# Alternating rope projections, rotary k rows issued by GpSimd, and a moved statistics step in an eight-core audio tower

## The chip, the cores and the metric

One Trainium2 chip, 8 cores. Each core runs the same program on its own 16 of the 128 sequences; nothing is exchanged between cores. The metric is the device time of the slowest core in microseconds (us). Engines are named as in the profile: PE (TensorE, with PEld its weight loader), DVE (VectorE), ACT (ScalarE), POOL (GpSimd), SP (SyncE, which here only issues DMAs). A "q" behind an engine's name is its queue of issues.

## The reference

Three layers over x (128 sequences, 125 frames, 40 features):

```python
h = _L0_tok_ref(x, ...)                          # 5-frame windows, linear to 128, relu, batch statistics
h = h + _L0_attn_ref(_layernorm(h), ...)         # latent attention (MLA) with rope, causal
h = h + _L0_ffn_ref(_layernorm(h), ...)          # 8 experts, each attention + MLP, top-2 gate

cq = layernorm(x @ W_dq, q_ln_g, q_ln_b)
Qr = apply_rope(cq @ W_qr)                       # q side: from the latent, 64 wide
Kr = apply_rope(x @ W_kr)                        # k side: from x, 128 wide
q, k = concat([Q, Qr]), concat([K, Kr])          # 16 + 2 columns per head
scores = einsum(q, k) * scale                    # causal softmax, times v, times W_o

# expert e, and the weighted sum over experts
h = gelu(gelu(x @ W1.T + bf1) @ W2.T + bf2)
y_e = _layernorm(x + h, g2, be2)
out = sum_e gated_e * y_e
```

`apply_rope` multiplies by a cosine and adds a rotated copy times a sine, so each side needs two projections: one of the columns and one of the columns with neighbours swapped.

## The kernel before

A core holds its 16 sequences as four groups of four (`NQ = 4`, `G = 4`; 121 tokens each, `C = 484` columns for a group). A prologue computes the batch statistics over all 32 groups of the batch and the MLA layer of group 0. Then comes one turn per group. A turn goes through 8 experts by 4 sequences of attention, steps written (e, b) below, and then through the 8 experts' MLPs. In the first three turns (`ahead`) the MLA layer of the next group n is woven into the same steps, and its four MLA attention steps (unit 0) follow the last expert's (unit 8) directly. All of it is written out by hand, engine by engine, with semaphores; each engine executes its own list in order, so what stands behind a wait waits too.

Attention scores are bf16 products of numbers split into three bf16 parts (top, mid, low). `q_part` and `k_part` hold the parts, and six DMAs per side stack pairs of parts (`PAIRS`) into `q_stack` and `k_stack`, 96 rows per head. Of each there are two, one for odd and one for even units. The MLA unit has 12 more rows, the rotary rows: `r_part[0..2]` hold the three parts of the rotated q side (partitions 0 to 15) and k side (partitions 32 to 47), and six DMAs per side bring them to rows 96 to 107 of stack 0. Only matmuls of the MLA unit contract over 108 rows.

The order around the change, in a turn with `ahead`:

- PE, step (5,2): `a_rope` (line 574) projects `cqT` (64 rows) and `x0T` (128 rows) into PSUM banks 6 and 4, the q side to partitions 0 to 31 and the k side to 32 to 63. An f32 matmul runs in two passes. Step (5,3) ends with the signal on which SP's stacks of unit 8 wait.
- DVE, ACT and POOL, steps (5,3) to (6,0): rotation (`a_rotate`, lines 1208 to 1212), then the three parts (lines 891, 1218, 896, 1460).
- SP: `stack_up` (line 356) of unit 8, then `stack_rotary` (line 369) of the next group, then `stack_up` of its units 0, 1 and 2. All stack DMAs of the turns are issued by SP, each with a semaphore.
- POOL: at (6,2) four additions for the next residual (`xbo`, line 1505); at (7,1) the power -1/2 (line 1449) that gives the reciprocal standard deviations for expert seven's first norm, which DVE uses at (7,2) (`z_tok`, line 1140).
- PE, step (7,3): before it the first score matmuls of unit 0 (`score_max`, line 451) wait for both stacks and the rotary rows.

The end of the last turn: per expert PE transposes y (line 522), DVE takes statistics (lines 1126, 1131, 1135), POOL the power, DVE centres and scales by g2 (line 1395), multiplies the reciprocal deviation by the gate's share (line 1402) and adds to `acc` (line 1405), which SP sends in two halves.

Of the kernel before, what the change touches and what calls it, by code (L numbers as in the profile page):

```python
# [89 lines left out]
def build_program(nc, args, x_dram, out):  # L90

    with ExitStack() as ctx:
# [98 lines left out]
        rotary_in = Signal("rotary_in", 2 * 16 * len(PAIRS))  # L191
# [126 lines left out]
        def _(sp):  # L318
# [40 lines left out]
            def stack_rotary(n):  # L359

                sp.wait_ge(b_done.sem, b_done.at(n, -STEPS + G))
                sp.nop(nofuse=True)
                for part, ready in enumerate((r_top, r_mid, r_low)):
                    sp.wait_ge(ready.sem, ready.at(n, 1))
                    sp.nop(nofuse=True)
                    for side, stack in enumerate((q_stack[0], k_stack[0])[:1 if n == 0 else 2]):
                        for i, pair in enumerate(PAIRS):
                            if pair[side] == part:
                                sp.dma_start(stack[STACK + i:STACK_R:len(PAIRS), :],  # L369
                                             r_part[part][side * HP:side * HP + ROPE, :]).then_inc(rotary_in.sem, 16)  # L370
# [36 lines left out]
        def _(pe):  # L407
# [33 lines left out]
            def score_max(q, unit, b, step):  # L441

                par, mla, n = parity(unit), unit == 0, rows_of(unit)
                if b == 0:
                    pe.wait_ge(q_in[par].sem, q_in[par].at(q, stack_count(unit)))
                    pe.wait_ge(k_in[par].sem, k_in[par].at(q, stack_count(unit)))
                    if mla:
                        pe.wait_ge(rotary_in.sem, rotary_in.at(q, rotary_in.n))
                pe.wait_ge(max_done.sem, max_done.at(q, step))
# [118 lines left out]
            def a_rope(n):  # L568

                pe.wait_ge(catT_out.sem, catT_out.at(n, 1))  # L570
                pe.nop(nofuse=True)
                for k, src, rows in ((0, cqT, QP), (1, x0T, D)):
                    for i in range(2):
                        m = pe.matmul(psum[HP * k:HP * (k + 1), 6 - 2 * i, 0:C],
                                      c_["mla_rope"][0:rows, (2 * k + i) * HP:(2 * k + i + 1) * HP], src[0:rows, :],
                                      start=True, stop=True, skip_group_check=True)
                m.then_inc(rope_proj.sem, 1)
# [252 lines left out]
        def _(act):  # L830
# [56 lines left out]
            def r_tops(n):  # L887

                act.wait_ge(rotary_done.sem, rotary_done.at(n, 1))
                act.wait_ge(rotary_in.sem, rotary_in.at(n, 0))  # L890
                act.activation(r_part[0][0:2 * HP, :], rotary[0:2 * HP, :], ACT.Copy).then_inc(r_top.sem, 1)
# [55 lines left out]
            def stack_rotary_k(part):  # L947
# [3 lines left out]
                for i, pair in enumerate(PAIRS):  # L951
                    if pair[1] == part:
                        act.dma_start(k_stack[0][STACK + i:STACK_R:len(PAIRS), :],
                                      r_part[part][HP:HP + ROPE, :]).then_inc(rotary_in.sem, 16)
# [136 lines left out]
        def _(dve):  # L1091
# [176 lines left out]
            def turn(q, ahead):  # L1268
# [115 lines left out]
                def second_norm(e):  # L1384
# [4 lines left out]
                               (stats2_done, aggr2_done, veps2_done, rstd2_done))  # L1389
                    g2 = wslice("g2_rows", e)[0:T]  # L1390
# [8 lines left out]
                def second_norm_out(e):  # L1399

                    dve.wait_ge(rstd2_done.sem, rstd2_done.at(q, e + 1))
                    dve.tensor_tensor(rg[0:T, :], rstd[0:T, :], v3(gated)[:, :, e], ALU.mult).then_inc(rg_done.sem, 1)
                    dve.wait_ge(rg_done.sem, rg_done.at(q, e + 1))
# [5 lines left out]
                    ins.then_inc(acc_done.sem, 1)  # L1409

# [14 lines left out]
                if not ahead:  # L1425
                    second_norm_out(E - 2)
# [3 lines left out]
                second_norm(E - 1)  # L1430
                if ahead:
# [6 lines left out]
        def _(pool):  # L1438
# [18 lines left out]
            def r_lows(n):  # L1457
# [3 lines left out]
                                   ALU.subtract).then_inc(r_low.sem, 1)  # L1461

# [12 lines left out]
            def turn(q, ahead):  # L1475
# [4 lines left out]
                def more(e, b):  # L1480
# [16 lines left out]
                    if e < E and b == 2:  # L1497
# [8 lines left out]
                        ins.then_inc(xbo_done.sem, 1)  # L1506
                    if ahead and (e, b) in ((0, 3), (2, 3), (3, 3)):
# [105 lines left out]
```

## Time and profile before

| | us |
|---|---|
| median of 3 runs (lowest, highest) | 916.09 (914.5, 917.0) |
| the profiled execution, device time | 913.73 |
| its span on the slowest core, core 2 | 911.1 |
| spans of the 8 cores | 905.6 to 911.1 |

| engine of core 2 | busy us | share |
|---|---|---|
| PE | 869.3 | 95% |
| DVE | 544.6 | 60% |
| ACT | 526.5 | 58% |
| POOL | 293.9 | 32% |

The span runs from the first to the last instruction of one core; the device time has 2.6 us more around it. A busy share near 95% on PE says that its work is most of the time, and that gains are to be had where PE waits or runs at a lower clock, or by less PE work. The chain that ended last gives PE 77% of the span and SP's queue 8%.

### The profile page before, as it was taken

To read this page: it belongs to the slowest core of one execution; us is meant where nothing else is said; L and a number is where in the kernel's file an instruction comes from. 1 tells how busy PE (TensorE), PEld (TensorE's weight loads), DVE (VectorE), ACT (ScalarE), POOL (GpSimd) and SP (SyncE) were. 2 spreads that over 40 slices of the span, in tenths; PEclk is the share of its full clock that TensorE was granted. 3 is DMA by queue.
4 is the path that set the end of the run, shared out by engine and by line. 5 is a ranking of instruction groups with operands and counts; after the bars stand their busy time and mean duration, and the time that the engine had idled before them with its cause. 6 is when DMAs were issued, how large, how long until landed. Compare 5 with 4: busy or idle time off the path is not lost.

```text
span 910.7 us, 25495 instructions; the slowest of 8 cores (905.6 to 911.1 us)
## 1 busy us (share of the span) xinstructions
PE 869.3 (95%) x10112; PEld 622.7 (68%) x10112; DVE 544.6 (60%) x1625; ACT 526.5 (58%) x958; POOL 293.9 (32%) x355
## 2 busy tenths in 40 slices
PE   7997879999999999999999999999999999999996
PEld 3454667887885558887875468887865478888552
DVE  3443325875653687875636688766536778566357
ACT  2432237776745566766554667676455676765642
POOL 0002013564310244553401355545101445451111
PEclk9999898999999999999999999999999999999998
DMA  6892323343410133434300324342200333431000
GB/s 151 196 301 81 70 66 96 105 122 80 107 37 1 28 103 79 115 91 109 94 3 0 82 62 119 88 128 74 70 1 13 79 90 97 126 93 51 1 0 11
DMA packets 70931, 73.36 MB, mean 81 GB/s; under 512 B 8214, under 2 KB 67862, under 8 KB 70558
## 3 DMA queue, kind: packets, MB, share of 16 engines
q1 hardware_dynamic: 68690, 70.03, 29.3%
q10 hardware_dynamic: 2124, 1.72, 0.8%
q8 instruction: 80, 1.31, 0.6%
q14 instruction: 37, 0.30, 0.1%
HBM read 16.45 MB, written 0.99 MB: 19 GB/s over the span
## 4 chain that ended last, share of the span: by engine, by line
PE 77%; SPq 8%; DVE 6%; ACT 3%; issue 3%; DMA 2%; ACTq 1%; POOL 1%; POOLq 0%; DVEq 0%
PE psum L754 11%; PE psum L499 11%; PE psum L810 11%; PE psum L451 6%; PE psum L413 6%; PE psum L527 6%; PE psum L468 5%; PE psum L478 5%; SPq L356 5%; PE psum L508 3%; SPq L369 2%; PE psum L540 2%; PE psum L514 2%; PE psum L522 2%; DVE neg_max L1151 2%
## 5 line engine op out<-in xcount | busy, mean ns | idle before, releaser
L852 ACT ACTIVATE probs<-psum 121x484 f32<-121x484 f32 x288 | 151.6, 574 | 92.8 <-PE psum L478 92.1
L1151 DVE TENSOR_REDUCE neg_max<-psum 121x8 bf16<-121x968 f32 x144 | 167.4, 1163 | 58.7 <-PE psum L451 37.8
L1449 POOL TENSOR_TENSOR rstd<-veps,minus_half 121x4 f32<-121x4 f32 x64 | 64.6, 1009 | 271.7 <-DVE veps L1135 271.7
L1061 ACT ACTIVATE h1T<-psum,ecols 128x484 f32<-128x484 f32 x128 | 83.9, 663 | 87.4 <-PE psum L754 82.9
L810 PE MATMUL psum<-h1T,w 128*128 128x484 f32 x256 | 123.6, 569 | 0.0
L754 PE MATMUL psum<-x1T,w 128*128 128x484 f32 x256 | 123.4, 571 | 0.0
L468 PE MATMUL psum<-q_stack,k_stack 96*121 96x121 bf16 (+1 forms) x1152 | 113.5, 222 | 0.0
L478 PE MATMUL psum<-ident_b,neg_max 121*121 121x121 bf16 x1152 | 112.5, 220 | 0.8 <-DVE neg_max L1151 0.8
L451 PEld LDWEIGHTS psum<-k_stack,q_stack 96*121 96x121 bf16 (+1 forms) x1152 | 82.7, 138 | 41.5 <-issue 22.8
L451 PE MATMUL psum<-k_stack,q_stack 96*121 96x121 bf16 (+1 forms) x1152 | 91.7, 223 | 15.2 <-DMA k_stack<-k_part 6.6
L478 PEld LDWEIGHTS psum<-ident_b,neg_max 121*121 121x121 bf16 x1152 | 91.2, 137 | 3.5 <-DVE neg_max L1151 1.1
L468 PEld LDWEIGHTS psum<-q_stack,k_stack 96*121 96x121 bf16 (+1 forms) x1152 | 90.4, 138 | 3.5 <-issue 1.6
L499 PE MATMUL psum<-probs,v_one 121*32 121x121 f32 x2304 | 89.8, 273 | 0.6 <-issue 0.2
L499 PE MATMUL psum<-probs,ones 121*32 121x121 f32 x2304 | 86.3, 266 | 0.0
L754 PEld LDWEIGHTS psum<-x1T,w 128*128 128x128 f32 x256 | 48.2, 190 | 53.8 <-issue 53.1
L810 PEld LDWEIGHTS psum<-h1T,w 128*128 128x128 f32 x256 | 45.9, 190 | 40.2 <-issue 39.8
L300 POOL TENSOR_TENSOR q_left<-q_left,q_part 128x484 f32<-128x484 f32 x36 | 39.7, 1103 | 89.9 <-ACT q_part L878 89.9
L1163 DVE TENSOR_TENSOR h1T<-psum,recip 128x242 f32<-128x242 f32 x64 | 26.2, 409 | 65.4 <-ACT recip L865 65.4
L499 PEld LDWEIGHTS psum<-probs,ones 121*32 121x32 f32 x2304 | 63.6, 109 | 0.0
L1126 DVE BATCH_NORM_STATS2 st<-psum 121x6 f32<-121x128 f32 x128 | 28.5, 285 | 57.5 <-PE psum L522 57.5
L499 PEld LDWEIGHTS psum<-probs,v_one 121*32 121x32 f32 x2304 | 53.2, 110 | 10.5 <-issue 1.7
L1505 POOL TENSOR_TENSOR xbo<-x_tok,bo_rows 121x128 f32<-121x128 f32 x128 | 57.1, 476 | 10.0 <-DVE z_tok L1140 10.0
(143 smaller groups left out, 1360.3 us busy)
## 6 DMA issues: line engine op xcount, KB each, us to landing
q_stack<-q_part SPq DMA_DIRECT2D x216, 121.0 KB, 2.4
k_stack<-k_part SPq DMA_DIRECT2D x204, 121.0 KB, 2.4
x1T<-in_x SPq DMA_DIRECT2D x15, 468.8 KB, 4.7
w<-in_w SPq DMA_DIRECT2D x2, 2048.0 KB, 15.4
k_stack<-k_part ACTq DMA_DIRECT2D x12, 121.0 KB, 3.1
out<-acc SPq DMA_DIRECT2D x3, 242.0 KB
wo<-in_wo SPq DMA_DIRECT2D x1, 512.0 KB, 5.5
bo_rows<-in_bo_rows SPq DMA_DIRECT2D x1, 512.0 KB, 6.9
```

Of the source, the lines that this page charges most:

```text
L413: m = pe.matmul(bank(g % SETS), c_["conv_w"][0:n * D_IN, j * D:(j + 1) * D], x[0:n * D_IN, first_seq:first_seq + G, shift:shift + T], star ...
L451: m = pe.matmul(psum[0:T, h // HG, (h % HG) * T:(h % HG + 1) * T], head(q_stack[par], h, b, n), head(k_stack[par], h, b, n), start=h % HG ...
L468: pe.matmul(at[:, h * T:(h + 1) * T], head(k_stack[par], half * HG + h, b, n), head(q_stack[par], half * HG + h, b, n), start=h == 0, stop ...
L478: m = pe.matmul(at[:, h * T:(h + 1) * T], neg_max[b % 2][0:T, half * HG + h:half * HG + h + 1].to_broadcast([T, T]), ident_b[0:T, 0:T], st ...
L499: m = pe.matmul(psum[HP * j:HP * (j + 1), 7, col_at:col_at + T], of, probs[b % 2][0:T, h * T:(h + 1) * T], start=g == 0, stop=g == 1, skip ...
L754: pe.matmul(bank(c), const["w1"][:, e * F + c * D:e * F + (c + 1) * D], x1T[:, e * C:(e + 1) * C], start=True, stop=True).then_inc(up_done ...
L810: m = pe.matmul(bank(4 + e % 2), const["w2"][:, e * F + c * D:e * F + (c + 1) * D], h1T[:, c * C:(c + 1) * C], start=c == 0, stop=c == FC - 1)
L852: act.activation(probs[b % 2][0:T, half * C:(half + 1) * C], psum[0:T, 2 + half, 0:C], ACT.Exp, scale=MLA_SCALE if unit == 0 else EXP_SCAL ...
L1061: act.activation(h1T[:, c * C:(c + 1) * C], bank(c), ACT.Gelu, bias=ecol(f"bf1_{c}", e)).then_inc(gelu1_done.sem, 1)
L1151: dve.tensor_reduce(neg_max[b % 2][0:T, :].rearrange("p (a h) -> p a h", a=2), psum[0:T, 0:2, 0:C].rearrange("p a (h k) -> p a h k", h=HG) ...
L1449: pool.tensor_tensor(dst[0:T, 0:m], src[0:T, 0:m], minus_half[0:T, 0:m], ALU.pow).then_inc(rstd_sig.sem, 1)
L1505: ins = pool.tensor_tensor(tok(xbo, i), tok(x_tok, i), wslice("bo_rows", e)[0:T], ALU.add)
```

## The change

Three independent edits.

1. `a_rope` takes its four matmuls in another order: first projection of the q side, first of the k side, second of the q side, second of the k side. The matmuls themselves are the same.
2. In the three turns that prepare a next group, the six rotary DMAs of the k side are issued by POOL instead of SP, at step (6,3), after POOL's additions. They signal a semaphore of their own (`later_rotary_k`; the first group's, issued by ACT as before, `first_rotary_k`), on which PE waits before the MLA scores and ACT before it writes the next rotary part.
3. In the last turn, DVE's order at the end is: gate scale of expert seven, statistics of expert eight, additions of expert seven, centring of expert eight. Before, the additions of expert seven stood ahead of the statistics.

```diff
@@ sp: stack_rotary
-                    for side, stack in enumerate((q_stack[0], k_stack[0])[:1 if n == 0 else 2]):
-                        for i, pair in enumerate(PAIRS):
-                            if pair[side] == part:
-                                sp.dma_start(stack[STACK + i:STACK_R:len(PAIRS), :],
-                                             r_part[part][side * HP:side * HP + ROPE, :]).then_inc(rotary_in.sem, 16)
+                    for i, pair in enumerate(PAIRS):
+                        if pair[0] == part:
+                            sp.dma_start(q_stack[0][STACK + i:STACK_R:len(PAIRS), :],
+                                         r_part[part][0:ROPE, :]).then_inc(rotary_in.sem, 16)
@@ pe: score_max
                         pe.wait_ge(rotary_in.sem, rotary_in.at(q, rotary_in.n))
+                        if q == 0:
+                            pe.wait_ge(first_rotary_k, 16 * len(PAIRS))
+                        else:
+                            pe.wait_ge(later_rotary_k, 16 * len(PAIRS) * q)
@@ pe: a_rope
-                for k, src, rows in ((0, cqT, QP), (1, x0T, D)):
-                    for i in range(2):
+                for i in range(2):
+                    for k, src, rows in ((0, cqT, QP), (1, x0T, D)):
@@ dve: the end of a turn
                 if not ahead:
-                    second_norm_out(E - 2)
+                    second_scale(E - 2)
+                    dve.wait_ge(rg_done.sem, rg_done.at(q, E - 1))
+                    second_stats(E - 1)
+                    second_add(E - 2)
+                    second_centre(E - 1)
                 if ahead:
                     row_max(n, 1, 0, G)
                     second_norm_out(E - 2)
-                second_norm(E - 1)
-                if ahead:
+                    second_norm(E - 1)
                     row_max(n, 1, 1, G + 1)
                 second_norm_out(E - 1)
@@ pool
+            def rotary_k(n):
+
+                pool.wait_ge(b_done.sem, b_done.at(n, -STEPS + G))
+                pool.wait_ge(r_low.sem, r_low.at(n, 1))
+                for part in range(3):
+                    for i, pair in enumerate(PAIRS):
+                        if pair[1] == part:
+                            pool.dma_start(k_stack[0][STACK + i:STACK_R:len(PAIRS), :],
+                                           r_part[part][HP:HP + ROPE, :]).then_inc(later_rotary_k, 16)
...
+                    if ahead and (e, b) == (6, 3):
+                        rotary_k(n)
```

`second_stats`, `second_centre`, `second_scale` and `second_add` are the two halves of `second_norm` and of `second_norm_out`, which call them in the old order elsewhere.

PE around the rope projections of a turn (y is `cqT`, 64 rows; x0T has 128 rows; the line numbers of the changed kernel are 4 higher). Before:

```order
L499 MATMUL psum<-probs,v_one 32x121 x8
L499 MATMUL psum<-probs,ones 32x121 x8
L574 MATMUL psum<-y,mla_rope 32x484 x2
L574 MATMUL psum<-x0T,mla_rope 32x484 x2
L451 MATMUL psum<-k_stack,q_stack 121x121 x8
L468 MATMUL psum<-q_stack,k_stack 121x121 x4
```

Now:

```order
L503 MATMUL psum<-probs,v_one 32x121 x8
L503 MATMUL psum<-probs,ones 32x121 x8
L578 MATMUL psum<-y,mla_rope 32x484
L578 MATMUL psum<-x0T,mla_rope 32x484
L578 MATMUL psum<-y,mla_rope 32x484
L578 MATMUL psum<-x0T,mla_rope 32x484
L455 MATMUL psum<-k_stack,q_stack 121x121 x8
L472 MATMUL psum<-q_stack,k_stack 121x121 x4
```

The sources alternate; between them the input goes from y to x0T or back three times instead of once.

SP from the last stack of unit 8 to the MLA unit's stacks of the next group (part numbers 0, 1, 2 are top, mid and low). Before:

```order
L356 DMA k_stack1<-k_part12 16x8x484
L369 DMA q_stack0<-r_part0 2x8x484 x3
L369 DMA k_stack0<-r_part0 2x8x484 x3
L369 DMA q_stack0<-r_part1 2x8x484 x2
L369 DMA k_stack0<-r_part1 2x8x484 x2
L369 DMA q_stack0<-r_part2 2x8x484
L369 DMA k_stack0<-r_part2 2x8x484
L356 DMA q_stack0<-q_part00 16x8x484 x3
L356 DMA k_stack0<-k_part00 16x8x484 x3
```

Now, and behind it POOL around its new issues, from step (6,0) to (7,1):

```order
L357 DMA k_stack1<-k_part12 16x8x484
L369 DMA q_stack0<-r_part0 2x8x484 x3
L369 DMA q_stack0<-r_part1 2x8x484 x2
L369 DMA q_stack0<-r_part2 2x8x484
L357 DMA q_stack0<-q_part00 16x8x484 x3
L357 DMA k_stack0<-k_part00 16x8x484 x3
```

```order
L1488 TENSOR_TENSOR r_part2<-rotary_left,r_part1 64x484
L301 TENSOR_TENSOR q_left<-q_left,q_part00 128x484
L301 TENSOR_TENSOR k_left<-k_left,k_part00 128x484
L1477 TENSOR_TENSOR rstd<-veps,minus_half 121x4
L309 TENSOR_TENSOR q_part02<-q_left,q_part01 128x484
L309 TENSOR_TENSOR k_part02<-k_left,k_part01 128x484
L1543 TENSOR_TENSOR xbo<-x_tok,bo_rows 121x128 x4
L1498 DMA k_stack0<-r_part0 2x8x484 x3
L1498 DMA k_stack0<-r_part1 2x8x484 x2
L1498 DMA k_stack0<-r_part2 2x8x484
L1477 TENSOR_TENSOR rstd<-veps,minus_half 121x4
```

Six issues leave SP's list ahead of the MLA stacks; they stand on POOL between the additions and the power of step (7,1).

DVE at the end of the program (yT1 is written for expert eight; acc and s_tok rows are the additions and the centring). Before:

```order
L1421 TENSOR_TENSOR yT1<-y2,x1T 128x484
L1402 TENSOR_TENSOR rg<-rstd,gated 121x4
L1405 SCALAR_TENSOR_TENSOR acc<-s_tok,rg,acc 121x128 x4
L1126 BN_STATS st6<-psum 121x6 x4
L1131 BN_AGGR mv<-st6 121x2 x4
L1135 TENSOR_SCALAR veps<-mv 121x4
L1395 SCALAR_TENSOR_TENSOR s_tok<-psum,mv,g2_rows 121x128 x4
L1402 TENSOR_TENSOR rg<-rstd,gated 121x4
```

Now:

```order
L1446 TENSOR_TENSOR yT1<-y2,x1T 128x484
L1419 TENSOR_TENSOR rg<-rstd,gated 121x4
L1134 BN_STATS st6<-psum 121x6 x4
L1139 BN_AGGR mv<-st6 121x2 x4
L1143 TENSOR_SCALAR veps<-mv 121x4
L1425 SCALAR_TENSOR_TENSOR acc<-s_tok,rg,acc 121x128 x4
L1407 SCALAR_TENSOR_TENSOR s_tok<-psum,mv,g2_rows 121x128 x4
L1419 TENSOR_TENSOR rg<-rstd,gated 121x4
```

The four additions moved from ahead of the statistics to between them and the centring.

## Rows read from the trace of the kernel before

**Rows 1.** Chain that ended last, first turn (start us, us, what)

```profile
222.63 3.48 PE psum L574 x8
...
252.75 2.28 DMA k_stack<-k_part
```

**Rows 2.** Timeline of SP, first turn (start us, us, engine line op out<-in xcount)

```profile
236.50 2.01 SPq L369 DMA_DIRECT2D q_stack<-r_part  x3
...
244.65 1.93 SPq L356 DMA_DIRECT2D q_stack<-q_part  x3
...
252.75 0.55 SPq L356 DMA_DIRECT2D k_stack<-k_part  x1
```

**Rows 3.** Timeline of PE at unit 0's first scores, three turns [idle before <-releaser]

```profile
255.12 0.63 PE L451 MATMUL psum<-k_stack,q_stack 108*121 108x121 bf16 x8 [1.34 <-DMA k_stack<-k_part]
...
258.43 0.61 PE L451 MATMUL psum<-k_stack,q_stack 108*121 108x121 bf16 x8
...
451.34 0.64 PE L451 MATMUL psum<-k_stack,q_stack 108*121 108x121 bf16 x8 [1.15 <-DMA k_stack<-k_part]
...
648.69 0.85 PE L451 MATMUL psum<-k_stack,q_stack 108*121 108x121 bf16 x8 [2.34 <-DMA k_stack<-k_part]
...
653.55 0.61 PE L451 MATMUL psum<-k_stack,q_stack 108*121 108x121 bf16 x8
```

**Rows 4.** Two stretches behind those waits: us, PE busy (x), PEclk, DMA share, GB/s

```profile
255.20:258.40 3.20, 3.20 (x62) 1.00 0.00 0
648.90:652.20 3.30, 3.30 (x34) 0.51 0.02 5
```

**Rows 5.** Instructions on k_stack: xcount, duration ns min/median/max, first and last start

```profile
L356 SPq DMA_DIRECT2D k_stack<-k_part x204: 546/598/1893, 137.3 to 824.7; - x102
L369 SPq DMA_DIRECT2D k_stack<-r_part x18: 609/609/610, 238.5 to 636.6; - x18
...
L953 ACTq DMA_DIRECT2D k_stack<-r_part x6: 620/629/1252, 88.7 to 94.9; - x6
```

**Rows 6.** Timeline of DVE, first turn, steps (7,2) and (7,3)

```profile
255.02 1.11 DVE L1140 TENSOR_SCALAR z_tok<-s_tok,mv,rstd 121x128 f32<-121x128 f32 x4
256.21 1.17 DVE L1151 TENSOR_REDUCE neg_max<-psum 121x8 bf16<-121x968 f32 x1
```

**Rows 7.** Timeline of POOL, first turn, steps (6,2) and (7,1)

```profile
243.55 1.69 POOL L1505 TENSOR_TENSOR xbo<-x_tok,bo_rows 121x128 f32<-121x128 f32 x4
252.99 1.01 POOL L1449 TENSOR_TENSOR rstd<-veps,minus_half 121x4 f32<-121x4 f32 x1 [7.75 <-DVE veps L1135]
```

**Rows 8.** Timeline of PE's weight loader in the rope projections, first turn

```profile
223.40 0.11 PEld L574 LDWEIGHTS psum<-y,mla_rope 64*32 64x32 f32 x1 [0.30 <-issue]
224.29 0.14 PEld L574 LDWEIGHTS psum<-x0T,mla_rope 128*32 128x32 f32 x2 [0.79 <-issue]
224.73 0.11 PEld L574 LDWEIGHTS psum<-x0T,mla_rope 128*32 128x32 f32 x1 [0.30 <-issue]
```

**Rows 9.** Timeline of PE, context matmuls of one step, first turn

```profile
230.41 0.62 PE L499 MATMUL psum<-probs,v_one 121*32 121x121 f32 x16
```

**Rows 10.** Timeline of all engines at the end of the program

```profile
903.15 0.16 DVE L1402 TENSOR_TENSOR rg<-rstd,gated 121x4 f32<-121x4 f32 x1
...
903.29 0.70 PE L522 MATMUL psum<-ident,yT 128*121 128x128 f32 x4 [1.64 <-DVE yT L1421]
903.35 1.14 DVE L1405 SCALAR_TENSOR_TENSOR acc<-s_tok,rg,acc 121x128 f32<-121x128 f32 x4
904.40 0.88 DVE L1126 BATCH_NORM_STATS2 st<-psum 121x6 f32<-121x128 f32 x4
...
905.88 1.12 DVE L1395 SCALAR_TENSOR_TENSOR s_tok<-psum,mv,g_rows 121x128 f32<-121x128 f32 x4
906.05 1.01 POOL L1449 TENSOR_TENSOR rstd<-veps,minus_half 121x4 f32<-121x4 f32 x1 [3.33 <-DVE veps L1135]
907.09 0.17 DVE L1402 TENSOR_TENSOR rg<-rstd,gated 121x4 f32<-121x4 f32 x1
```

More of the change, by code:

```diff
@@ L188, in build_program @@
         first_x = [ctx.enter_context(nc.semaphore(f"first_x{i}")) for i in range(X_GROUPS)]
-        rotary_in = Signal("rotary_in", 2 * 16 * len(PAIRS))
+        rotary_in = Signal("rotary_in", 16 * len(PAIRS))
+        first_rotary_k, later_rotary_k = (ctx.enter_context(nc.semaphore(n)) for n in ("first_rotary_k", "later_rotary_k"))
         (hbn_done, h_out, hbnT_done, z0_done, z0T_done, x0T_done,
@@ L890, in r_tops @@
                 act.wait_ge(rotary_in.sem, rotary_in.at(n, 0))
+                if n == 1:
+                    act.wait_ge(first_rotary_k, 16 * len(PAIRS))
+                elif n > 1:
+                    act.wait_ge(later_rotary_k, 16 * len(PAIRS) * (n - 1))
                 act.activation(r_part[0][0:2 * HP, :], rotary[0:2 * HP, :], ACT.Copy).then_inc(r_top.sem, 1)
@@ L953, in stack_rotary_k @@
                         act.dma_start(k_stack[0][STACK + i:STACK_R:len(PAIRS), :],
-                                      r_part[part][HP:HP + ROPE, :]).then_inc(rotary_in.sem, 16)
+                                      r_part[part][HP:HP + ROPE, :]).then_inc(first_rotary_k, 16)
             def first():
@@ L1382, in turn, with second_stats @@
                     first_norm_out(E - 1)
-                def second_norm(e):
+                def second_stats(e):
                     i = 7 - e % 2
@@ L1389, in second_norm, with second_centre @@
                                (stats2_done, aggr2_done, veps2_done, rstd2_done))
+                def second_centre(e):
+                    i = 7 - e % 2
                     g2 = wslice("g2_rows", e)[0:T]
@@ L1397, in second_norm, with second_scale, second_add @@
                     ins.then_inc(w_done.sem, 1)
-                def second_norm_out(e):
+                def second_norm(e):
+                    second_stats(e)
+                    second_centre(e)
+                def second_scale(e):
                     dve.wait_ge(rstd2_done.sem, rstd2_done.at(q, e + 1))
                     dve.tensor_tensor(rg[0:T, :], rstd[0:T, :], v3(gated)[:, :, e], ALU.mult).then_inc(rg_done.sem, 1)
+                def second_add(e):
                     dve.wait_ge(rg_done.sem, rg_done.at(q, e + 1))
@@ L1409, in second_norm_out @@
                     ins.then_inc(acc_done.sem, 1)
+                def second_norm_out(e):
+                    second_scale(e)
+                    second_add(e)
                 for e in range(E):
```

## The prediction

> **What bounds the kernel now.** I read the chain of work that ended last first, then the timelines of the queue and the engine it names. Through the attention steps the chain is TensorE back to back, the rope projections with 3.48 us among it, and near the end of a turn it leaves TensorE for SP's queue and one transfer of 2.28 us [rows 1]. SP's timeline shows why: its twelve rotary issues take from 236.50 to 244.65, 8.15 us, and only behind them come the twelve stacks of the MLA unit, the last issued at 252.75 [rows 2]. TensorE's timeline shows what that costs: the first score matmul on 108 rows (the MLA unit, the only one with rotary rows) waits 1.34, 1.15 and 2.34 us in the three turns that prepare a next group, each time for a stack transfer [rows 3]. The reader should see a second cost there. After the first gap TensorE went on at a granted clock of 1.00 (2.4 GHz); after the gap of 2.34 us it ran 3.3 us at 0.51 (1.2 GHz) [rows 4]. From the first to the second score matmul group of that unit it took 258.43 - 255.12 = 3.31 us in the first turn and 653.55 - 648.69 = 4.86 in the third [rows 3], so the low clock cost 1.55 us. Stall and clock together: 1.34 + 1.15 + 2.34 + 1.55 = 6.4 us that a timely stack would give back.
>
> **Part 1, the rotary k side on POOL.** SP loses 6 of 12 rotary issues per turn, half of 8.15 us, 4.1. Its last stack landed at 252.75 + 2.28 = 255.03 [rows 1]; 4.1 earlier is 250.9. TensorE would arrive by itself at 255.12 - 1.34 = 253.78, so SP has 2.8 us to spare, more than any of the three gaps.
>
> What can be late next is POOL. It issues at step (6,3), behind the four xbo additions that end at 243.55 + 1.69 = 245.24, and in front of its next power, which starts at 252.99 because it waits for DVE [rows 7]. So six issues and the last landing have 253.78 - 245.24 = 8.5 us. The trace has no DMA issued by POOL. From below I bound one issue by SP's for the same transfer, 0.61 us, from above by the longest stack issue, 1.89; ACT's six issues of these transfers took 0.62 to 1.25 [rows 5]. Between those ends I take the nearest POOL row: its power on 4 columns takes 1.01 us, hardly more work than starting an instruction [rows 7]. With 1.0 us each and SP's 2.28 us from issue to landing, the sixth lands 5 x 1.0 + 2.3 = 7.3 us after 245.24, in time by 1.2. The limit is (8.5 - 2.3) / 5 = 1.24 us per issue. The power behind them is untouched up to 7.75 / 6 = 1.29 us per issue, and the z_tok standardisation that it feeds up to 1.46, since that starts 1.02 us after the power could end [rows 6, 7]. The Trainium skill (DMA: Bandwidth & Descriptors, Latency and other measured facts) puts the first byte of a GpSimd DMA at about 1 us where SP's and ACT's queues need about 0.6; no run here shows the former, and by it the six would also be in time.
>
> With the gap closed the next releaser is close: z_tok ends at 256.13, the row maximum behind it takes 1.17, to 257.3 [rows 6], and TensorE would ask for it at 258.43 - 1.34 = 257.1. I leave 0.2 us per turn, 0.6 in all. The waits that are added: TensorE's on the k rows stands where it waits for the stacks already, with all its work behind it; POOL's on r_low (its own subtraction at step (6,0)) and on b_done (scores of the MLA unit, done before the turn began) are met long before, and behind them stands only the power; ACT's on the k rows comes a turn later, on transfers long landed. Part 1: -6.4 + 0.6 = -5.8 us.
>
> **Part 2, the alternation.** Four projections of two passes each; those from cqT contract over 64 rows, those from x0T over 128. Each writes 32 partitions, the first kind 0 to 31, the second 32 to 63. Inside one kind the weight loader idles 0.30 us and loads for 0.11, a step of 0.41 per pass, ahead of the matmul that needs it; at the one crossing of before, from cqT to x0T, it sat idle for 0.79 us, and the next load came at 224.29, 0.89 after the load at 223.40, where two steps are 0.81; the step behind it is 0.44 [rows 8]. That crossing already goes from one output group to the other, and nothing overlapped. Other matmuls do overlap: sixteen passes of the context matmul, all over 121 rows, in four output groups, fit in 0.62 us [rows 9]. So I read the crossing as a change of shape that empties the array. The change has three crossings where there was one: two more at 0.08 + 0.03 us, 0.22 per group of sequences. The first group's projection is on the chain and so are those of the three turns (TensorE has no idle time around them, and SP's first release for unit 8 lies right behind): 4 x 0.22 = +0.9 us. Two rules of the Trainium skill pull against each other here. "TensorE: Matmul & The Clock Gate" (Part 3: Packing small matmuls) says that outputs in distinct groups of 32 columns run at the same time; "TensorEngine Tiling (Array Packing)" (Tiling Modes) says that a change of the tile's shape drains the array. By the second the sum stands, by the first alone it would be 7.8 us lower; the crossing in the trace sides with the second.
>
> **Part 3, the end.** Before, the four acc additions of expert seven run from 903.35, under the transposes of expert eight, which start at 903.29 and take 0.70, to 903.99; the statistics begin at 904.40, the power at 906.05, and while it runs DVE centres, from 905.88 to 907.00, so the scale starts at 907.09, bound by the power and by DVE within 0.1 [rows 10]. Now DVE does nothing from 903.31 (end of the scale of expert seven) until the transposes arrive, some 0.04 after 903.99. The statistics begin 0.37 earlier, the power ends at 906.05 + 1.01 - 0.37 = 906.69, but the additions (1.14) and the centring (1.12) now both stand behind the statistics: 904.03 + 1.48 (statistics to centring before, 905.88 - 904.40) + 1.14 + 1.12 = 907.8, less some 0.1 that DVE's instructions overlap. The scale starts at about 907.7 instead of 907.09: +0.6 us. The additions had cover; it is given away for a power that was hidden already.
>
> **The sum.** -5.8 + 0.9 + 0.6 = -4.3 us. The profiled execution took 913.73 us, so 909.4; the median of the three runs is 916.09, 2.4 above it, and I forecast against that: 911.8. Faster or slower means 0.3% here, 2.7 us, about what a measurement of this kernel can tell from none.
>
> **The rivals.**
> - The output groups overlap after all. Then each group's projections take half of 3.48, 1.74 less instead of 0.22 more: 4 x 1.96 = 7.8, giving 904.0. For it: the sixteen passes; against: the crossing, which is the same pair of operands. 5%.
> - POOL is late by less than the old gaps. At 1.5 us per issue the sixth lands at 5 x 1.5 + 2.3 = 9.8, 1.3 us late in each turn; the 0.6 of DVE is then hidden: -4.3 + 3.9 - 0.6 = -1.0, 915.1. For it: ACT's longest issue, 1.25; against: its usual 0.63. 15%.
> - POOL is the new bound. At the upper end, 1.89, the sixth lands at 11.7, TensorE stalls 3.2 us in all three turns and, since a gap of 2.34 halved the clock, loses 1.55 us each time: 3 x 4.75 - 6.4 + 0.9 + 0.6 = +9.4, 925.5. It decides from the stall at which the clock falls, between 1.34 and 2.34 us, that is 1.5 to 1.7 us per issue. For it: POOL runs instructions of 1.0 to 1.1 us for little work, DVE is busy beside it, and nothing in the trace prices the issue; against: it needs over twice SP's price. The Trainium skill (SBUF — State Buffer, Who interferes with whom) knows a way there, DVE instructions that keep GpSimd from writing its descriptors; DVE's work in that stretch reads mostly PSUM, and no row here shows such a stall. 14%.
> - The gap closes, but something behind it (the row maximum, ACT's exponentials) takes back most: half of part 1, about 914.7. 9%.
>
> **How the numbers follow.** The forecast keeps 57%, its own range 909.5 to 913.5 (0 to 0.5 us per turn for DVE, the gaps of other cores and runs). Faster by over 0.3%: 53 of these 57 and the overlap's 5, 0.58. Within: the small lateness, the 9% and 4 of the forecast, and 1 of the bound, 0.29. Slower: 0.13. The range over all, 908.3 to 917.5, leaves out the overlap and the upper end of the late POOL.
>
> **What would show it.** Right: no idle time before the 108-row score matmuls beyond 0.3 us, granted clock 1.00 behind them in all turns, rotary k issues on POOL of about 1 us, done before 252; the projections 3.7 us with three idle stretches of the weight loader; the last scale 0.6 us later after the transposes. Wrong: a wait of TensorE for k_stack<-r_part, a power at (7,1) that waits for POOL itself, projections near 1.8 us, or a shorter end.

## The result, and the profile after

The changed kernel took 911.38 us (median of five runs, 909.75 to 912.41), beside 916.09 of the kernel before in the same session (914.38 to 917.59): ratio 0.9955, 95% interval 0.9939 to 0.9971, that is 4.1 us less, 2.7 to 5.6. The forecast was 911.8. On the chips of the experiments many executions ran with one die at a lower clock; all times below are of executions without that, and readings over cores leave out those cores.

The profiled execution is that of core 6, the slowest, with a span of 908.2 us; its eight cores lie between 905.2 and 908.2, where those of before lay between 905.6 and 911.1. The lines of PE are four higher than before (L451 is now L455, L574 is L578), DVE's and POOL's by up to 38.

First SP's queue, first turn; it answers to [rows 2]:

```profile
238.11 4.07 SPq L369 DMA_DIRECT2D q_stack<-r_part  x6
243.71 1.90 SPq L357 DMA_DIRECT2D q_stack<-q_part  x3
...
251.92 0.55 SPq L357 DMA_DIRECT2D k_stack<-k_part  x1
```

Six rotary issues in 4.07 us, where twelve took 8.15. Between 242.2 and 243.7 SP now stands idle: the stack that unit 0's rows go into is read until then by the score matmuls of unit 7, and SP waits for the last of them. The chain of the same turn shows it, and how late the last stack still lands:

```profile
243.35 0.24 PE psum L482 x4
243.71 0.61 SPq L357
...
251.92 4.33 DMA k_stack<-k_part
256.35 0.64 PE psum L455 x8
```

In all 24 turns (eight cores, three turns each) SP stands idle there for 0.98 to 1.96 us, where it was 0.16 before. Its last stack is issued 3.5 us ahead of TensorE's question (the end of its own work before those scores) in the mean, after 1.0: that is 2.5 us of relief, not the 4.1 that the six issues took. In the first and third turns it also takes longer from issue to landing (3.7 and 3.3 us in the mean, after 2.3), so that there it lands within 0.8 us of the question on all cores. Then POOL's timeline of the same turn, with the six that were moved; it answers to [rows 7]:

```profile
245.21 1.69 POOL L1543 TENSOR_TENSOR xbo<-x_tok,bo_rows 121x128 f32<-121x128 f32 x4
246.84 3.52 POOL L1498 DMA_DIRECT2D k_stack<-r_part  x6
254.66 1.03 POOL L1477 TENSOR_TENSOR rstd<-veps,minus_half 121x4 f32<-121x4 f32 x1 [4.29 <-DVE veps L1143]
```

The power behind the issues still waits 4.29 us for DVE, so nothing behind them was pushed. The instructions on k_stack by POOL, count and then ns min/median/max, as in [rows 5], with the time to the landing:

```profile
L1498 POOL DMA_DIRECT2D k_stack<-r_part x18: 562/565/728, 246.8 to 641.5; - x18
...
DMA to landing us min/median/max: 2.4/2.7/3.6
```

An issue costs 0.565 us, less than the 0.61 on SP's queue. Now PE at unit 0's first scores in the three turns, as in [rows 3]:

```profile
256.35 0.64 PE L455 MATMUL psum<-k_stack,q_stack 108*121 108x121 bf16 x8 [0.90 <-DMA k_stack<-k_part]
...
259.66 0.61 PE L455 MATMUL psum<-k_stack,q_stack 108*121 108x121 bf16 x8
...
451.98 0.64 PE L455 MATMUL psum<-k_stack,q_stack 108*121 108x121 bf16 x8 [0.35 <-DVE neg_max L1159]
...
647.57 0.64 PE L455 MATMUL psum<-k_stack,q_stack 108*121 108x121 bf16 x8 [0.35 <-DVE neg_max L1159]
```

and the stretches behind them (us, PE busy, granted clock, DMA share, GB/s), as in [rows 4]:

```profile
256.40:259.70 3.30, 3.30 (x63) 1.00 0.00 0
452.00:455.30 3.30, 3.30 (x63) 1.00 0.02 5
647.60:650.90 3.30, 3.30 (x63) 1.00 0.02 5
```

Gaps of 1.15 to 2.34 us on core 2 (0.84 to 1.92 on core 6) have become 0.35, but for one of 0.90, and the clock is 1.00 (2.4 GHz) behind all of them; the second score group comes 3.31 us behind the first. On the other seven cores the gap is 0.35 or 0.36 in every turn but one (0.47). Over all eight cores the three gaps sum to 1.14 us in the mean, where before they summed to 4.10 (2.97 to 4.98), and the stretch at half clock, which four of the eight cores had before, is gone. The chain of work that ended last now gives SP's queue 1% of the span, after 8%:

```profile
PE 83%; DVE 7%; ACT 3%; DMA 2%; issue 2%; ACTq 1%; SPq 1%; POOL 1%; DVEq 0%
```

The alternation, in PE's weight loader, as in [rows 8]:

```profile
223.98 0.14 PEld L578 LDWEIGHTS psum<-y,mla_rope 64*32 64x32 f32 x2 [0.19 <-issue]
224.91 0.14 PEld L578 LDWEIGHTS psum<-x0T,mla_rope 128*32 128x32 f32 x2 [0.79 <-issue]
225.84 0.14 PEld L578 LDWEIGHTS psum<-y,mla_rope 64*32 64x32 f32 x2 [0.79 <-issue]
226.76 0.14 PEld L578 LDWEIGHTS psum<-x0T,mla_rope 128*32 128x32 f32 x2 [0.79 <-issue]
```

Three idle stretches of 0.79 us where there was one; the block takes 3.71 us on the chain, after 3.48, and in the first group's 3.68, after 3.45. Last the end of the program, as in [rows 10]:

```profile
899.73 0.70 PE L526 MATMUL psum<-ident,yT 128*121 128x128 f32 x4 [1.64 <-DVE yT L1446]
900.53 0.89 DVE L1134 BATCH_NORM_STATS2 st<-psum 121x6 f32<-121x128 f32 x4 [0.78 <-PE psum L526]
...
902.01 1.13 DVE L1425 SCALAR_TENSOR_TENSOR acc<-s_tok,rg,acc 121x128 f32<-121x128 f32 x4
902.19 1.04 POOL L1477 TENSOR_TENSOR rstd<-veps,minus_half 121x4 f32<-121x4 f32 x1 [3.02 <-DVE veps L1143]
903.18 1.13 DVE L1407 SCALAR_TENSOR_TENSOR s_tok<-psum,mv,g_rows 121x128 f32<-121x128 f32 x4
904.22 0.15 DVE L1419 TENSOR_TENSOR rg<-rstd,gated 121x4 f32<-121x4 f32 x1
```

From the end of the transposes (900.43) to the last scale it takes 3.80 us on every core, after 3.10. The power is done at 903.23, a microsecond before the scale: DVE, which now does additions and centring in a row, is what it waits for.

### The profile page after: what moved, and what is told of

Its sections match the earlier page's. It is cut to its first block, busy times and chain, and to the rows that moved or that the text cites. A ratio compares the mean times of both kernels' runs of the same rounds, so it can differ in the third digit from the quotient of the medians.

```text
span 908.2 us, 25499 instructions; the slowest of 8 cores (905.2 to 908.2 us)
## 1 busy us (share of the span) xinstructions
PE 868.5 (96%) x10112; PEld 620.4 (68%) x10112; DVE 544.1 (60%) x1625; ACT 527.0 (58%) x958; POOL 304.6 (34%) x373
## 3 DMA queue, kind: packets, MB, share of 16 engines
q10 hardware_dynamic: 2124, 1.72, 0.8%
## 4 chain that ended last, share of the span: by engine, by line
PE 83%; DVE 7%; ACT 3%; DMA 2%; issue 2%; ACTq 1%; SPq 1%; POOL 1%; DVEq 0%
PE psum L503 13%; PE psum L758 12%; PE psum L814 11%; PE psum L455 7%; PE psum L531 7%; PE psum L472 6%; PE psum L482 6%; PE psum L413 5%; PE psum L512 4%; PE psum L544 3%; PE psum L518 2%; DVE neg_max L1159 2%; PE psum L526 2%; PE psum L578 2%; DVE st L1134 1%
## 5 line engine op out<-in xcount | busy, mean ns | idle before, releaser
L455 PEld LDWEIGHTS psum<-k_stack,q_stack 96*121 96x121 bf16 (+1 forms) x1152 | 82.1, 137 | 38.3 <-issue 24.8
L455 PE MATMUL psum<-k_stack,q_stack 96*121 96x121 bf16 (+1 forms) x1152 | 91.0, 222 | 12.4 <-DVE neg_max L1159 5.1
L413 PE MATMUL psum<-x1T,conv_w 80*128 80x484 f32 (+1 forms) x128 | 56.5, 601 | 5.3 <-DMA conv_w<-in_conv_w 4.8
```

The lines of the kernel that those rows point to most:

```text
L413: m = pe.matmul(bank(g % SETS), c_["conv_w"][0:n * D_IN, j * D:(j + 1) * D], x[0:n * D_IN, first_seq:first_seq + G, shift:shift + T], star ...
L455: m = pe.matmul(psum[0:T, h // HG, (h % HG) * T:(h % HG + 1) * T], head(q_stack[par], h, b, n), head(k_stack[par], h, b, n), start=h % HG ...
```

## The experiments

### The parts by themselves

Part 1 alone (projections and end as before the change):

```diff
-                for i in range(2):
-                    for k, src, rows in ((0, cqT, QP), (1, x0T, D)):
+                for k, src, rows in ((0, cqT, QP), (1, x0T, D)):
+                    for i in range(2):
...
-                    second_scale(E - 2)
-                    dve.wait_ge(rg_done.sem, rg_done.at(q, E - 1))
-                    second_stats(E - 1)
-                    second_add(E - 2)
-                    second_centre(E - 1)
+                    second_norm_out(E - 2)
+                    second_norm(E - 1)
```

> The rotary k side on POOL alone; the rope order and the end as before. If the shorter SP queue is the whole gain and the other two parts cost, this beats the changed kernel: against before -3 x (mean gap of about 1.6 us less 0.35 us that DVE's row maximum leaves) - 1.55 for the low clock = about -5.5 to -6.3 us (ratio 0.993 to 0.994), rope block 3.48 us, last scale 3.10 us behind the last transpose. If the rope order or the end brought part of the gain, this is no faster than the changed kernel (-4.7 us, 0.9949).

Measured: 910.39 and 910.68 us, beside 916.55 to 918.02 of before on that chip (median 917.3), -6.7 us; the ratio's interval, 0.979 to 1.001, is too wide to hold against the other parts.

> Part 1 alone once more, since its first interval was too wide to hold against the other parts. Theory (the parts add up): the whole change less parts 2 and 3, -4.7 - 1.6 = -6.3 us against before, ratio 0.9931 (0.9920 to 0.9945). Rival (parts 2 and 3 cost nothing in time, or give something): -4.7 or less, 0.995 or nearer to 1.

Measured, on another chip: 908.65 and 910.01, beside a median of 915.6 of before: -6.3 us from two executions, without an interval. The gaps are 0.35 to 0.49 in all turns and cores, with no low clock.

Parts 2 and 3 without part 1 (SP issues both sides again):

```diff
-                    for i, pair in enumerate(PAIRS):
-                        if pair[0] == part:
-                            sp.dma_start(q_stack[0][STACK + i:STACK_R:len(PAIRS), :],
+                    for side, stack in enumerate((q_stack[0], k_stack[0])[:1 if n == 0 else 2]):
+                        for i, pair in enumerate(PAIRS):
+                            if pair[side] == part:
+                                sp.dma_start(stack[STACK + i:STACK_R:len(PAIRS), :],
...
-                    if ahead and (e, b) == (6, 3):
-                        rotary_k(n)
```

> The alternating rope order and the moved statistics without the POOL issues. If both cost: rope block 3.71 instead of 3.48 us in all four groups and the last scale 3.80 instead of 3.10 us behind the last transpose, 4 x 0.23 + 0.7 = +1.6 us against before (ratio 1.002), with the waits for k_stack as long as before. If the alternation overlaps or the earlier statistics help when the rest is unchanged: -0.5 us or more.

Measured: 916.66 to 918.50, median 918.45, beside 917.3 of before, +1.2 us; the ratio's interval, 0.992 to 1.004, allows no verdict.

> Parts 2 and 3 without part 1, once more for the same reason: SP issues both sides. Theory: four groups x 0.23 + 0.70 at the end = +1.6 us against before, ratio 1.0018; the gaps before the 108-row scores stay as before, 0.4 to 2.4 us, with a stack transfer as releaser. Rival (the alternation or the early statistics give time): 0.998 or less.

Measured: 1.0006, interval 0.9991 to 1.0021, +0.5 us with +1.6 inside the interval; a gain of over 0.1% lies outside it. The gaps are back (0.35 to 2.38 us, 3.0 to 4.8 in three turns), with the low clock behind seven of the 24. So part 1 gives all of the gain, and the other two give some of it back by the traces, 1.6 us; the measured times alone leave between 0.8 gained and 1.9 lost.

### Why the two kinds of projection don't overlap

The changed kernel with the q side contracted over 128 rows too; the operand's other 64 rows are zeros, written once, which add nothing to the sums:

```diff
-                    for k, src, rows in ((0, cqT, QP), (1, x0T, D)):
+                    for k, src, rows in ((0, cqT, D), (1, x0T, D)):
...
+            dve.memset(y2[D // 2:D, :], 0.0)
```

> The changed kernel with the q side's projections contracted over 128 rows like the k side's: the weights of rows 64 to 127 are zeros already, the tile's rows 64 to 127 are set to zero once at the start, the sum is the same. If the change of shape (64 rows, 128 rows) is what keeps the two output groups from overlapping: rope block about 1.75 us instead of 3.71, 4 x 1.96 = 7.8 us less than the changed kernel, some of it given back where DVE or ACT becomes the releaser. If the output groups do not overlap for another reason (the shared PSUM bank, the two sources): block 3.3 to 3.5 us, under 1.7 us gained.

Measured: 904.37 and 902.71 us, beside a median of 917.3 of before: -13.7 us from two executions, without a usable interval. PE's timeline in its first turn:

```profile
223.20 0.57 PE L578 MATMUL psum<-y,mla_rope 128*32 128x484 f32 x1
223.21 0.57 PE L578 MATMUL psum<-x0T,mla_rope 128*32 128x484 f32 x1
223.61 0.57 PE L578 MATMUL psum<-y,mla_rope 128*32 128x484 f32 x1
223.62 0.57 PE L578 MATMUL psum<-x0T,mla_rope 128*32 128x484 f32 x1
```

The passes start in pairs, 0.01 us apart, a pair every 0.40. The block from its first pass to the next scores takes 1.73 us instead of 3.71.

The same with the projections in the old order, one kind behind the other:

```diff
-                for i in range(2):
-                    for k, src, rows in ((0, cqT, D), (1, x0T, D)):
+                for k, src, rows in ((0, cqT, D), (1, x0T, D)):
+                    for i in range(2):
```

> The same 128-row projections in the order of before (both of the q side, then both of the k side). Tells the order from the shape. If the order matters: no crossing cost but no overlap beyond one pass at the crossing, block 2.9 to 3.4 us, 1.3 to 3 us less than the changed kernel over four groups. If TensorE overlaps them whatever the order: block near 1.75 us like the alternating one.

Measured: no time of this run can be held against the others; on cores 2 to 7 of the profile the block takes 1.75 us, pairs again. The passes of x0T stand behind all of y's in the list here, and by the trace the first of them starts 0.01 us behind y's first: TensorE didn't keep to the order of its list here. So with equal rows the overlap needs no alternation, and with 64 and 128 rows alternation doesn't bring it.

### Is the gap SP's lateness, and by how much?

Half of part 1: the three k rows of the top part stay on SP's queue, POOL issues three (the rest as part 1 alone).

```diff
+                    if n and part == 0:
+                        for i, pair in enumerate(PAIRS):
+                            if pair[1] == part:
+                                sp.dma_start(k_stack[0][STACK + i:STACK_R:len(PAIRS), :],
+                                             r_part[part][HP:HP + ROPE, :]).then_inc(top_rotary_k, 16)
...
-                for part in range(3):
+                for part in (1, 2):
```

> Part 1 by half: the three k rows of the top part stay on SP's queue, POOL issues the other three. SP is relieved by about 2.0 us per turn instead of 4.1. Theory (the gap is SP's lateness and nothing else): the gaps of 1.15 and 1.34 vanish down to the row maximum's 0.3 to 0.4, the gap of 2.3 shrinks to 0.3 to 0.5 and the clock stays at 1.00 behind it; the time is within 1 us of part 1 alone, about -6 us against before (0.9935). Rival (what was gained came from taking work off the transfers, not off the queue's time): half the gain, about -3 us (0.997), with gaps of some 0.7 to 1.2 left and a k_stack or q_stack transfer as their releaser.

Measured: 909.35, 911.23 and 911.80, ratio 0.9942, interval 0.9918 to 0.9965, about -5.3 us. On cores 2 to 7 of the profile 14 of 18 gaps are 0.35 or 0.36; four are 1.03 to 1.80, each with one of SP's stacks as releaser. Core 2's is the largest:

```profile
254.04 0.73 PE L462 MATMUL psum<-k_stack,q_stack 108*121 108x121 bf16 x8 [1.80 <-DMA k_stack<-k_part]
...
258.90 0.61 PE L462 MATMUL psum<-k_stack,q_stack 108*121 108x121 bf16 x8
```

There the clock fell (4.86 us to the second group). Half of the issues moved give most of the time, and SP's queue says why: its wait for unit 7's matmuls is gone in the first two turns (0.17 us idle) and short in the third (0.47), and its last stack is issued 3.0 us ahead of TensorE's question in the mean, where it was 1.0 before and 3.5 with all six moved. The first three issues bring 2.0 us, their whole length; the other three bring 0.5, since SP waits instead. What they add is a reserve against turns such as core 2's.

The load the other way: the kernel before, with six more copies on SP's queue per turn, into a scratch tile that nothing reads.

```diff
+                if n:
+                    sp.wait_ge(spare_in, 16 * len(PAIRS) * (n - 1))
+                    for i, pair in enumerate(PAIRS):
+                        sp.dma_start(spare[16 * i:16 * i + ROPE, :], r_part[2][HP:HP + ROPE, :]).then_inc(spare_in, 16)
```

> The kernel before with six more issues on SP's queue per turn, each a copy of 16 rows into a scratch tile that nothing reads: the load on the queue by the size that part 1 takes away, the other way. Theory (SP's lateness sets the gap one to one, and a gap of some 2 us drops the clock): the gap before the first 108-row scores grows by 6 x 0.61 = 3.7 us in each turn, to about 5.0, 4.9 and 6.0; behind each the clock falls to 0.5 and costs 1.55 us (before: in one turn of three): 3 x 3.7 + 2 x 1.55 = +14 us against before, 930. Rival (SP's queue has slack, and the gap came from elsewhere): within 3 us of before.

Measured: one execution, 929.93 us, against a median of 916.48 of before on that chip, +13.5. The profile is of another execution; core 4 in it, SP and then PE:

```profile
244.50 3.74 SPq L377 DMA_DIRECT2D spare<-r_part  x6
```

```profile
258.53 1.06 PE L459 MATMUL psum<-k_stack,q_stack 108*121 108x121 bf16 x8 [5.36 <-DMA k_stack<-k_part]
263.53 0.61 PE L459 MATMUL psum<-k_stack,q_stack 108*121 108x121 bf16 x8
```

On cores 2 to 7 the three gaps sum to 15.4 us in the mean, where these cores had 4.1 in the profile of before: 11.2 more, 3.74 per turn, what the six copies take on the queue in the turn shown (4.65 in core 2's). And the clock fell behind all 18 gaps: the second group came 4.83 to 6.08 us behind the first, 3.31 at full clock, which sums to 6.4 us per core after 0.8. Together 16.8, and the spans of these cores grew by 16.8 in the mean (908.5 to 925.3).

### Another queue in POOL's place

Part 1 alone, with ScalarE issuing the six at the same step:

```diff
+                    if ahead and (e, b) == (6, 3):
+                        act.wait_ge(b_done.sem, b_done.at(n, -STEPS + G))
+                        act.wait_ge(r_low.sem, r_low.at(n, 1))
+                        for part in range(3):
+                            for i, pair in enumerate(PAIRS):
+                                if pair[1] == part:
+                                    act.dma_start(k_stack[0][STACK + i:STACK_R:len(PAIRS), :],
...
```

> Part 1 with ScalarE in POOL's place: its queue issues the six k rows at the same step (6,3). Theory (a queue is only as free as the engine that issues): six issues of 0.62 us = 3.7 us stand in line with the exponentials of that step, so the next score group's exponentials come up to 3.7 us later and TensorE waits for ACT or for the PSUM bank it holds; some of it has slack, I expect gaps of 1 to 3 us per turn there, with or without a low clock behind them, and no gain against before or a loss: -2 to +6 us. Rival (any queue other than SP does as well): the time of part 1 alone, -6 us, with no new wait of TensorE on ACT.

Measured: 921.28 to 922.23, ratio 1.006, interval 1.0036 to 1.0084: 5 us slower than before, some 11 slower than with POOL. Its timelines in the first turn, of ACT and then of PE:

```profile
245.90 3.98 ACTq L1055 DMA_DIRECT2D k_stack<-r_part  x6
249.98 1.04 ACT L856 ACTIVATE probs<-psum 121x484 f32<-121x484 f32 x2 [3.39 <-issue]
```

```profile
248.04 0.66 PE L455 MATMUL psum<-k_stack,q_stack 96*121 96x121 bf16 x8
250.61 0.67 PE L472 MATMUL psum<-q_stack,k_stack 96*121 96x121 bf16 x4 [1.90 <-ACT probs L856]
```

The exponentials stand behind the issues, and PE waits 1.90 us for them; in all three turns 5.6. The stretch behind that wait had a granted clock of 0.50 (1.2 GHz):

```profile
250.60:254.00 3.40, 3.39 (x48) 0.50 0.64 179
```

The 108-row gap is gone here as well (at most 0.36 us): SP was relieved, and the wait had moved.

### How much cover POOL's issues have

The changed kernel with six, then twelve, copies into scratch tiles on POOL's queue ahead of the six k rows:

```diff
                 pool.wait_ge(r_low.sem, r_low.at(n, 1))
+                for i, pair in enumerate(PAIRS):
+                    pool.dma_start(spare0[16 * i:16 * i + ROPE, :], r_part[2][HP:HP + ROPE, :]).then_inc(spare_in, 16)
```

> The changed kernel with six more issues on POOL's queue ahead of the six k rows, copies of 16 rows into a scratch tile that nothing reads: POOL then stands as if one issue cost 1.13 us instead of 0.565. Theory (the six have cover; the prediction put its end at 1.24 us per issue): the last k row is issued 246.84 + 0.73 + 10 x 0.565 = 253.2 and lands 2.7 later, at 255.9, when TensorE asks at 255.5 to 256.0; so gaps of 0.35 to 0.8 us, no low clock, the time within 1.5 us of the changed kernel, about -4 against before (0.9945 to 0.997). Rival (the copies or the descriptors disturb something beside them: DVE, the other queues, the following power): a loss of several us with waits of another kind.

Measured: 911.47 to 914.14, median 911.99 of five, ratio 0.9961, interval 0.9937 to 0.9984. No low clock, as expected, but the first and third turns have gaps of up to 1.57 us, not 0.8, some released by POOL's rows and some by SP's last stack; in the second turn they stay at 0.35.

> The same with twelve more issues, as if one cost 1.7 us. This is the prediction's rival of POOL as the new bound, made on purpose. Theory: the last k row is issued at 246.84 + 0.73 + 16 x 0.565 = 256.6 and lands at 259.3, 3.3 to 3.8 us behind TensorE's question; POOL's power comes at 257.2 instead of 254.66, still ahead of that landing. Gaps of 3.3 to 4 us with k_stack<-r_part as releaser in all three turns, the clock at half behind each, 1.55 us or more: 3 x (3.5 - 0.4 + 1.55) = +14 us against the changed kernel, +9 against before (1.008 to 1.012). Rival (the prediction's count of the cover is short, since other work than the six has to be done first): no wait on k_stack<-r_part, the time that of the changed kernel.

Measured: 920.86, ratio 1.0056, interval 1.0040 to 1.0072: nine us slower than the changed kernel. POOL's timeline of the slowest core, first turn, PE's at the three first scores, and the clock behind them:

```profile
249.71 2.87 POOL L1504 DMA_DIRECT2D spare<-r_part  x6
252.57 3.39 POOL L1508 DMA_DIRECT2D k_stack<-r_part  x6
255.98 1.03 POOL L1481 TENSOR_TENSOR rstd<-veps,minus_half 121x4 f32<-121x4 f32 x1
```

```profile
257.54 1.05 PE L459 MATMUL psum<-k_stack,q_stack 108*121 108x121 bf16 x8 [2.31 <-DMA k_stack<-r_part]
...
458.20 0.80 PE L459 MATMUL psum<-k_stack,q_stack 108*121 108x121 bf16 x8 [2.43 <-DMA k_stack<-r_part]
...
657.28 0.63 PE L459 MATMUL psum<-k_stack,q_stack 108*121 108x121 bf16 x8 [2.28 <-DMA k_stack<-r_part]
```

```profile
257.60:260.80 3.20, 3.20 (x26) 0.50 0.00 0
458.30:461.50 3.20, 3.20 (x30) 0.53 0.03 5
657.40:660.60 3.20, 3.20 (x62) 1.00 0.02 5
```

The wait has the releaser that the rival named, 2.3 to 2.4 us and not 3.3 to 3.8, since a copy into whole rows takes 0.48 us on POOL's queue and the landing 2.0. The clock fell in two turns of three, on two of the cores in one.

### The version that beats both

Part 1, the projections over equal rows, and the end as before the change:

```diff
-                    for k, src, rows in ((0, cqT, QP), (1, x0T, D)):
+                    for k, src, rows in ((0, cqT, D), (1, x0T, D)):
...
-                    second_scale(E - 2)
-                    dve.wait_ge(rg_done.sem, rg_done.at(q, E - 1))
-                    second_stats(E - 1)
-                    second_add(E - 2)
-                    second_centre(E - 1)
+                    second_norm_out(E - 2)
+                    second_norm(E - 1)
```

> Part 1 kept, the projections alternating and all contracted over 128 rows (rows 64 to 127 of the q operand are zeros), the end as before the change. Theory (the two kinds of projection were kept apart by their shape; the reordered end costs 0.7): the rope block takes 1.7 us instead of 3.48, four times 1.75 = -7.0; part 1 -5.5 to -6.5; the last scale 3.1 us behind the last transposes again, not 3.8. About -13 us against the kernel before, ratio 0.985 to 0.987. Rival (the time taken out of the block comes back as a wait behind it): rope block 1.7 but the gaps before the next scores or the 108-row scores grow by up to 1.7 each, ratio near 0.993.

Measured: 902.55 and 904.32, ratio 0.9862, interval 0.9827 to 0.9896: -12.6 us. The block takes 1.72 us in the three turns, the gaps before unit 0's scores are 0.35 but for two, and the last scale stands 3.10 us behind the last transposes again. Against the version with equal rows and the new end the time can't tell; the traces say 0.7.

## Why the prediction was right

**Part 1** was forecast at -5.8 and came to -6.3 and -6.7, from two executions each. The two runs with SP's load changed show the step on which the rest stood: lateness of the queue goes into the gap, one to one when it grows, and the low clock comes on top. SP's relief was not as worked out. The prediction let the last stack land 4.1 us earlier, with 2.8 to spare. It had no wait of SP in it, and none was there before; now SP waits for unit 7's matmuls, and in two turns of three the landing takes longer. Against TensorE's question the last stack landed 1.4, 1.0 and 1.4 us late before (the three turns, mean of the cores); now it is 0.1 late, 1.3 early and 0.1 early. The 2.8 to spare were used up in two turns of three, and the gap still closed because DVE holds TensorE for 0.35 us there in any case. That they just sufficed is luck: the forecast doesn't contain it. Three further sizes were off. POOL's issue costs 0.565 us, not 1.0; the nearest row had been the wrong one to take, an instruction that computes instead of SP's issue of the same transfer. The limit of 1.24 us per issue was somewhat high: with six copies ahead, where the twelve take 6.48 us or 1.08 per k row, POOL's rows already come last in the first turn on five cores, behind gaps of 0.78 to 1.11 us. And what comes next is DVE's row maximum, as said, but that of the step before, which holds unit 0's first scores for 0.35 us in each turn; at the second group, where I had put 0.2, there is no idle time. Why SP's last stacks land later is not shown: POOL's transfers lie beside them, but with three rows moved the last stack of the first turn took 2.3 to 3.8 us too, and there POOL's rows had landed 1.3 to 4.2 us before its issue.

The gain was read from one core, the slowest. In the mean over the cores the three gaps fell by 3.0 us and the low clock by 0.8; less the 1.6 of parts 2 and 3 that is 2.2, and the spans of the profiled executions fell by just that in the mean (908.5 to 906.3). The time is that of the slowest core, which had lost 6.4 us where the mean is 4.9, and so fell by more. The forecast took the loss of one core in one execution for that of the median time and didn't argue it; that it fits within 0.4 us is in part luck.

**Part 2** was forecast at +0.22 for each of four groups; the block grew by 0.23 in all four groups. Reading the crossing as a change of shape was right, and the runs with equal rows show it: the overlap of output groups holds when both sides have the same rows, in either order. The Trainium skill's two rules (TensorE: Matmul & The Clock Gate, Part 3: Packing small matmuls; TensorEngine Tiling (Array Packing), Tiling Modes) are both borne out so: 1.72 us for the block where the shapes agree, 3.48 to 3.71 where they differ.

**Part 3** was forecast at +0.6 and came to +0.70 on all eight cores. The statistics begin 0.10 behind the transposes instead of 0.04, and DVE's instructions overlap by less than assumed.

**The sum** was -4.3; measured -4.1 by the ratio, -4.7 by the medians. The rival of POOL as the new bound didn't occur, and twelve copies more show that it was real: 920.9 us, with its releaser and its low clock. The rival of the overlap failed for the reason given.

Open: the times don't settle the 1.6 us of parts 2 and 3, which rest on the traces. Why SP's last stacks land later, and why single issues on its queue are long (2.19 us for one with three rows moved), stays open too. The prediction looked for a stall between 1.34 and 2.34 us at which the clock falls; the gaps below show that no single length decides it.

## What to carry to other kernels

When one queue issues for many, ask first which transfer at its end is waited for, and what the queue itself will wait for once it is earlier; move only as many issues as that leaves room for, and a reserve, and give them to an engine that stands idle at that moment for another reason: on ScalarE the same six cost 11 us more than on GpSimd, since the exponentials stood behind them. Before output groups of small matmuls are put in turns, give them the same number of contraction rows; zeros cost no time here, and the order then hardly matters (1.72 us against 1.75). Work that is brought forward past other work has to be compared with the cover that both had: at the end the additions had lain under the transposes, and the power was hidden already.

## What the runs showed of the hardware

- A DMA issue on GpSimd's queue took 0.565 us into every sixth row of a stack and 0.48 into rows of a scratch tile that lie together; SP took 0.61 for the former and 0.57 to 0.59 for most of the latter.
- SP's last stacks of the k side in the first turn landed later after the change, from a cause that is not shown: of before and of after, core 6,

```profile
DMA to landing us min/median/max: 2.4/2.6/3.5
```

```profile
DMA to landing us min/median/max: 3.0/3.5/4.3
```

- With equal rows TensorE ran passes of two output groups in pairs even where the list has all of one group first (block of 1.75 us for eight passes, against 3.48 with 64 and 128 rows).
- The clock behind a gap of TensorE was not settled by the gap's length alone. In these runs the shortest gap before the 108-row scores with a fall was 1.69 us, the longest without one 2.48; behind those of 3.9 and more it always fell. A fall cost 1.4 to 2.8 us, by the distance to the second score group (4.75 to 6.08 us instead of 3.31).
